# A GRU over table rows: SyncE fetches one block of each turn with one-row DMAs, ring of 14 steps

## The diff under test

SyncE, which before had nothing to do between the last store of the table and the store of the result, fetches one block (step 5 of the ring, block 3) of every turn; GpSimd leaves that block out. GpSimd multiplies the row numbers of those blocks by 1,536, SyncE stores them to HBM and loads them back onto one partition, and then, for each turn, loads 32 of them at a time into registers and issues one DMA of one row for each. TensorE waits for that block on a count of its own. The ring has 14 steps, so there are 13 full turns and a rest of 6 steps (11 and 12 before). The softmax at the end works in place, without two of its buffers.

```diff
-RING = 16
+RING = 14
+SLOW_STEP = 5
+SLOW_BLOCK = 3
+BATCH_ROWS = 32
...
+    slow_rows = nc.dram_tensor("slow_rows", [TURNS + 1, P], I32, kind="Internal").ap()
+    ROW_BYTES = 4 * GATES
+    table_bytes = table.rearrange("r n -> (r n)").unsqueeze(0).bitcast(U8)
...
+        slow_offsets = sb("slow_offsets", [P, TURNS + 1], I32)
+        slow_line = sb("slow_line", [1, (TURNS + 1) * P], I32)
...
 # SyncE, after its stores of the table
+                sp.wait_ge(s_offsets, 1)
+                sp.dma_start(slow_rows.rearrange("n p -> p n"), slow_offsets[:, :]).then_inc(s_slow_rows, 16)
+            sp.wait_ge(s_slow_rows, 16)
+            sp.dma_start(slow_line[:, :], slow_rows.rearrange("n p -> (n p)").unsqueeze(0)
+                         ).then_inc(s_slow_line, 16)
+            for q in range(AHEAD):
+                sp.wait_ge(s_store[q], 16 * table_stores(q))
+            sp.wait_ge(s_padrow, 16 * 2)
+            sp.wait_ge(s_slow_line, 16)
+            slot = ring_rows(SLOW_STEP, SLOW_BLOCK).bitcast(U8)
+
+            def slow_block(turn):
+                for first in range(0, P, BATCH_ROWS):
+                    _, offset = nc.values_load_multi_w_load_instructions(
+                        slow_line[0:1, bass.ds(turn * P + first, BATCH_ROWS)], engines=[sp.engine],
+                        min_val=0, max_val=(ITEMS + P) * ROW_BYTES,
...
+                    if first == 0:
+
+                        if isinstance(turn, int):
+                            sp.wait_ge(s_slot[SLOW_STEP][SLOW_BLOCK], 16)
+                        else:
+                            sp.wait_ge(s_free[1], (turn - 1) * RING + SLOW_STEP + 1)
+                    for i in range(BATCH_ROWS):
+                        p = first + i
+                        sp.dma_start(slot[p:p + 1, :], table_bytes[:, bass.ds(offset[i], ROW_BYTES)]
+                                     ).then_inc(s_slow, 16)
+
+            slow_block(0)
+            with sp.Fori(1, TURNS + 1) as turn:
+                slow_block(turn)
...
 # GpSimd
+            pool.tensor_scalar(slow_offsets[:, :], row_f[:, SLOW_BLOCK, RAW + SLOW_STEP:STEPS:RING],
+                               float(ROW_BYTES), None, ALU.mult).then_inc(s_offsets, 1)
...
                     for k in CHAINS[c]:
+                        if (s, k) == (SLOW_STEP, SLOW_BLOCK):
+                            continue
...
 # TensorE, transpose_rows
-                        if n == 0:
+                        if n == 0 and (s, k) == (SLOW_STEP, SLOW_BLOCK):
+                            pe.wait_ge(s_slow, (turn + 1) * (P * 16))
+                        elif n == 0:
                             pe.wait_ge(s_slot[s][k], turn * 16 + (32 if s < RAW else 16))
```

More of the change, by code:

```diff
@@ L8 @@
 I32 = mybir.dt.int32
+U8 = mybir.dt.uint8
 ALU = mybir.AluOpType
@@ L49, in gru @@
     LEFT = STEPS - RAW - TURNS * RING
+    assert SLOW_STEP < min(RAW, LEFT)
     BOTH = range(len(CHAINS))
@@ L126, in gru @@
         logits = sb("logits", [P, BLOCKS, CLASSES])
-        shifted = sb("shifted", [P, BLOCKS, CLASSES])
         exps = sb("exps", [P, BLOCKS, CLASSES])
-        probs = sb("probs", [P, BLOCKS, CLASSES])
         top = sb("top", [P, BLOCKS])
@@ L168, in gru @@
         s_slot = [[sem(f"slot{s}_block{k}_gathered") for k in range(BLOCKS)] for s in range(RING)]
+        s_offsets = sem("slow_offsets_ready")
+        s_slow_rows = sem("slow_offsets_stored")
+        s_slow_line = sem("slow_offsets_on_one_partition")
+        s_slow = sem("slow_rows_fetched")
         s_x = per_chain("x_turned")
@@ L194, in over_table_steps, with table_stores @@
             one_turn(TURNS, LEFT)
+        def table_stores(q):
+            return len(range(q, GROUPS, AHEAD)) + (3 if q == GROUPS % AHEAD else 0)
         def columns(i):
@@ L230, in _ @@
             sp.dma_start(table[ITEMS + 1:ITEMS + 1 + P, :], last[:, 2, :]).then_inc(s_last, 16)
+            with nc.allow_non_contiguous_dma("a column of row offsets for each turn, written once"):
+                sp.wait_ge(s_offsets, 1)
[13 more added lines that the diff above has]
+                        min_val=0, max_val=(ITEMS + P) * ROW_BYTES,
+                        skip_runtime_bounds_check_because="row numbers are clamped where they are made")
+                    if first == 0:
[10 more added lines that the diff above has]
+                slow_block(turn)
             sp.wait_ge(s_prob, 1)
-            sp.dma_start(out.rearrange("(k p) n -> p k n", p=P), probs[:, :, :]).then_inc(s_out, 16)
+            sp.dma_start(out.rearrange("(k p) n -> p k n", p=P), exps[:, :, :]).then_inc(s_out, 16)
             sp.wait_ge(s_out, 16)
@@ L273, in _ @@
             pool.wait_ge(s_idx, 7)
+            pool.tensor_scalar(slow_offsets[:, :], row_f[:, SLOW_BLOCK, RAW + SLOW_STEP:STEPS:RING],
+                               float(ROW_BYTES), None, ALU.mult).then_inc(s_offsets, 1)
             pool.tensor_copy(row_table[:, :, :], row_f.rearrange("p k t -> p t k")).then_inc(s_idx, 1)
             pool.wait_ge(s_idx, 8)
+            pool.wait_ge(s_offsets, 1)
             pool.wait_ge(s_pins, 2)
@@ L289, in _ @@
             for q in range(AHEAD):
-                stores = len(range(q, GROUPS, AHEAD)) + (3 if q == GROUPS % AHEAD else 0)
-                pool.wait_ge(s_store[q], 16 * stores)
+                pool.wait_ge(s_store[q], 16 * table_stores(q))
             for t in range(RAW, STEPS):
@@ L509, in _ @@
             act.wait_ge(s_soft, 3)
-            act.activation(exps[:, :, :], shifted[:, :, :], ACT.Exp).then_inc(s_exp, 1)
+            act.activation(exps[:, :, :], logits[:, :, :], ACT.Exp).then_inc(s_exp, 1)
         @block.vector
@@ L594, in _ @@
             dve.wait_ge(s_soft, 2)
-            dve.tensor_tensor(shifted[:, :, :], logits[:, :, :],
+            dve.tensor_tensor(logits[:, :, :], logits[:, :, :],
                               top[:, :].unsqueeze(2).to_broadcast([P, BLOCKS, CLASSES]), ALU.subtract
@@ L602, in _ @@
             dve.wait_ge(s_soft, 5)
-            dve.tensor_tensor(probs[:, :, :], exps[:, :, :],
+            dve.tensor_tensor(exps[:, :, :], exps[:, :, :],
                               inv_total[:, :].unsqueeze(2).to_broadcast([P, BLOCKS, CLASSES]), ALU.mult
```

## The computation

```python
def step(h, inp):
    x_t, m_t = inp                       # x = emb[item_seq]; m = item_seq != 0
    mx = x_t @ W + b_i
    mh = h @ U + b_r
    z = jax.nn.sigmoid(mx[:, :D] + mh[:, :D])
    r = jax.nn.sigmoid(mx[:, D:2 * D] + mh[:, D:2 * D])
    hh = jnp.tanh(mx[:, 2 * D:] + r * mh[:, 2 * D:])
    h_new = z * h + (1.0 - z) * hh
    h = jnp.where(m_t[:, None], h_new, h)
...
logits = h_last @ Wout + bout
return jax.nn.softmax(logits, axis=-1)
```

## The kernel as it stood

| | |
|---|---|
| median of 3 runs | 1055.27 us |
| the profiled execution, its own time | 1056.77 us |
| its span | 1055.0 us |
| busy: TensorE, VectorE, GpSimd, ScalarE | 972.0, 796.6, 779.7, 599.3 us |
| L302, GpSimd's gathers of table rows | 752, 712.7 us busy, mean 948 ns, 229.3 us idle before them |
| chain that ended last | PE 47%, POOL 34%, issue 12%, DMA 3% |
| DMA queue q0 (GpSimd's) | 151.05 MB, 50.3% of 16 engines' span |
| median from issue to landing of a table gather | 3.0 us |

### Profiler output for the unedited kernel

How to read it: one execution, slowest core, us unless ns; L and a number is a source line. 1 busy time by engine, 2 the same in 40 slices (tenths; PEclk the granted TensorE clock), 3 DMA queues, 4 the chain that set the end, 5 groups by cost and what they waited for, 6 DMA issues and landing times.

```text
span 1055.0 us, 16268 instructions
## 1 busy us (share of the span) xinstructions
PE 972.0 (92%) x5201; PEld 754.8 (72%) x5201; DVE 796.6 (76%) x2074; ACT 599.3 (57%) x1292; POOL 779.7 (74%) x820
## 2 busy tenths in 40 slices
PE   6999999999999999999999888888888888888886
PEld 4556888777777777777777666666666666666664
DVE  3444668888888888888888777777777777777776
ACT  2334555666666666666666555555555555555554
POOL 6677777777777777777777777777777777777773
PEclk9999999999999999999999999999999999999999
DMA  9997555555555555555555555555555555555553
GB/s 356 411 370 271 159 158 158 158 158 157 157 157 157 157 157 159 156 156 157 158 157 157 158 158 156 157 157 157 157 157 157 157 158 157 157 157 158 157 158 95
DMA packets 59444, 184.75 MB, mean 175 GB/s; under 512 B 14830, under 2 KB 16408, under 8 KB 59416
## 3 DMA queue, kind: packets, MB, share of 16 engines
q0 software_dynamic: 49664, 151.05, 50.3%
q1 hardware_dynamic: 8356, 32.47, 7.7%
q10 hardware_dynamic: 1396, 0.91, 0.3%
HBM read 158.30 MB, written 26.07 MB: 175 GB/s over the span
## 4 chain that ended last, share of the span: by engine, by line
PE 47%; POOL 34%; issue 12%; DMA 3%; DVE 2%; ACT 1%; SPq 0%; POOLq 0%; DVEq 0%; ACTq 0%
POOL arena L302 34%; PE bank L387 12%; PE bank L393 8%; PE bank L389 8%; PE bank L375 7%; PE bank L318 5%; PE bank L381 3%; DMA rows<-turned 1%; PE bank L358 1%; PE bank L363 1%; PE bank L359 1%; PE bank L323 1%; DVE h L554 1%; ACT cand L491 1%; DVE rh L549 1%
## 5 line engine op out<-in xcount | busy, mean ns | idle before, releaser
L302 POOL DMA_INDIRECT arena<-table,row_table x752 | 712.7, 948 | 229.3 <-issue 225.0
L489 ACT ACTIVATE bank<-bank,b_gates 128x256 f32<-128x256 f32 x400 | 179.7, 449 | 251.1 <-PE bank L393 251.1
L375 PE MATMUL bank<-ident,arena 128*128 128x128 f32 x1504 | 265.3, 279 | 60.4 <-DMA arena<-table,row_table 60.3
L375 PEld LDWEIGHTS bank<-ident,arena 128*128 128x128 f32 x1504 | 184.8, 141 | 141.2 <-DMA arena<-table,row_table 103.4
L564 DVE SCALAR_TENSOR_TENSOR bank<-bank,cand 128x256 f32<-128x256 f32 x400 | 173.1, 433 | 122.5 <-ACT cand L491 120.9
L387 PE MATMUL bank<-h,U_sb 128*128 128x256 f32 x800 | 258.8, 405 | 0.9 <-DVE h L554 0.9
L491 ACT ACTIVATE cand<-pre,bi 128x256 f32<-128x256 f32 x400 | 204.0, 510 | 85.7 <-DVE pre L558 85.7
L549 DVE SCALAR_TENSOR_TENSOR rh<-bank,br,r 128x256 f32<-128x256 f32 x400 | 193.6, 484 | 71.2 <-ACT r L487 69.1
L393 PE MATMUL bank<-h,U_sb 128*128 128x256 f32 x800 | 240.2, 382 | 0.0
L389 PE MATMUL bank<-h,U_sb 128*128 128x256 f32 x800 | 237.9, 379 | 0.0
L487 ACT ACTIVATE r<-bank,b_gates 128x256 f32<-128x256 f32 x400 | 190.2, 475 | 45.9 <-PE bank L387 42.5
(11 more groups left out here) (57 smaller groups left out, 236.7 us busy)
## 6 DMA issues: line engine op xcount, KB each, us to landing
table<-proj SPq DMA_DIRECT2D x24, 768.0 KB, 5.4
arena<-table,row_table POOLq DMA_INDIRECT x752, 3.0
arena<-in_L_rec_emb SPq DMA_DIRECT2D x12, 512.0 KB, 10.3
rows<-turned SPq DMA_DIRECT2D x12, 512.0 KB, 10.4
raw<-rows,row_table POOLq DMA_INDIRECT x48, 5.1
seq<-in_r_item_seq ACTq DMA_DIRECT2D x1, 400.0 KB, 10.4
table<-proj SPq DMA_DIRECT2D x2, 192.0 KB
out_probs<-probs SPq DMA_DIRECT2D x1, 200.0 KB, 2.6
```

What stands on the lines that cost most here:

```text
L302: pool.indirect_dma_start(ring_rows(s, k), None, table, bass.IndirectOffsetOnAxis(row_table[:, t, k:k + 1], 0)).then_inc(s_slot[s][k], 16)
L375: pe.matmul(dst[:, i * P:(i + 1) * P], ring_row(s, k, g), ident[:, :], start=(i == 0), stop=False, is_transpose=True, skip_group_check=True)
L489: act.activation(update_sum[c], update_sum[c], ACT.Sigmoid, bias=b_gates[:, 0:1]).then_inc(s_z[c], 1)
```

## Expected

The prediction took the second half to be bound by GpSimd issuing gathers: 1055.3 - 17.5 (14 gathers fewer) + 1 (shorter ring) = about 1038.5 us, range 1034 to 1180.

## Timing with the edit

Change in run time: -1.2%.

The changed kernel took 1042.6 us (median of 4 runs, 1041.42 to 1044.85) against 1055.46 us (4 runs, 1055.12 to 1055.97): 12.9 us less, a ratio of 0.9877 with a 95% interval of 0.9865 to 0.9890. The profiled execution is the slowest of the four, 1044.85 us, with a span of 1043.0 us.

What follows compares the result with a forecast made beforehand.

Steps and rivals of the forecast that it cites:

- a SyncE that can't keep up: SyncE's block fetch: 80 us a block instead of 69, 13 periods adding some 143 us, about 1180 us; slower overall had 0.34.
- The main cause of the gain: Second half: GpSimd issuing gathers sets the pace, about 1.252 us a gather and 5.01 us for the four of a step.
- SyncE keeps up: SyncE's block fetch: 128 DMAs and register loads, 41 to 66 us by earlier issues, probably just fit into 68.9 us.
- The danger of 0.1 us a register: SyncE's register loading: 0.1 us on top of a 0.51 us issue would make 78 us a block.
- TensorE can follow: TensorE after 580 us: some 94 steps hold about 0.66 us of slack each, 62 us in all.
- the whole of 14 x 1.252 = 17.5 us: GpSimd's gathers: taking 14 of 752 away saves 17.5 us.
- GpSimd gathers throughout from the start of the table phase, so its count of gathers sets the end: From the table phase on: GpSimd's number of gathers fixes the end time; 14 fewer save 17.5 us.
- 1 us for the shorter ring: Ring of 14 instead of 16: can hold GpSimd back once, when it first comes round; 1 us allowed.

## Review

### Why the forecast held, and where its sum was off

The forecast was 1038.5 us, in a range of 1034 to 1180; 1042.6 us were measured. The range was wide because it also covered a SyncE that can't keep up, so that the time lies in it says little; the figure itself is 4.1 us off. The main cause of the gain is the one forecast: the second half is paced by GpSimd issuing gathers at 1.25 us each, and the change takes 14 of 752 away from it. Letting GpSimd gather those 14 blocks again, into a tile that nobody reads, with everything else of the change in place, took 15.4 us back (1057.98 us). The ring of 14 steps alone did nothing (1055.39 against 1055.32 us).

**SyncE keeps up.** The forecast put its DMAs at 41 to 66 us a block by the issues of 0.32 and 0.51 us seen before, with the price of the register loads unknown, and said that it probably just fits into 68.9 us. It took 50.2 us a block, register loads included, and stood still for 194 us in all until TensorE released the block. The turn that it must fit is shorter than the forecast's in the first half, 61.2 us, so the upper end of 66 us would not have fitted there. The danger of 0.1 us a register was not there: a load of 32 took 2.04 us. The 1,792 one-row DMAs also cost the other engines nothing: with nobody fetching the block the kernel took 1039.65 us, and with SyncE fetching it, but storing the offsets a little later, 1039.65 us too.

**TensorE can follow.** Right: the gain came through, and from 600 to 700 us TensorE was busy for 95.04 us, against 87.86 us with the ring of 14 alone. But the forecast took the whole of 14 x 1.252 = 17.5 us, as if GpSimd set the time up to its last gather. With nobody fetching the block only 15.74 us were gained over the ring alone. In those two traces a gather that landed late (4.1 and 4.2 us after its issue; the median is 3.0), with 8 and 7 gathers behind it, is where GpSimd leaves the chain of waits; 13 of the 14 come before it, 16.25 us.

**The step that failed** is the one that read "GpSimd gathers throughout from the start of the table phase, so its count of gathers sets the end": the moment at which it begins counts just as much, and the sum had no term for it. In its place stood 1 us for the shorter ring, which alone cost nothing; by luck that 1 us made up for most of the gather that didn't count. SyncE's store of the row offsets, 1,792 writes of 4 bytes, was issued right behind the last stores of the table; GpSimd's first table gather, which waits for the landing of those stores, moved from 99.44 to 102.86 us, and as GpSimd has no slack afterwards, the delay came out at the end. Issuing the same store behind the landing of the table brought the first gather back to 99.81 us and the kernel to 1039.65 us, 2.95 us less than the change as it stands.

So, from the kernel with the ring of 14 alone, 1055.39 - 16.25 (13 gathers that count) + 3.02 (first gather at 102.86 instead of 99.84 us) = 1042.2 us, against 1042.6 us measured; the 0.4 us between is well within the spread of the change's runs (1041.42 to 1044.85), and the 102.86 us is known from one of them only.

It was the news of the landing that came late, not the data: the last data packet of the table's stores ended at 98.80 us in the changed kernel and at 98.70 us with the ring alone, the last increment of their semaphore came at 102.60 and 99.06 us. The Trainium skill, page "DMA: Bandwidth & Descriptors", section "Queues, rings and completion order", says that a DMA's semaphore increment is a strongly ordered write, which lands only after every earlier write of the same DMA engine, whichever queue it came from. These times agree with it. But with the store moved, gathers of GpSimd's own queue beside it landed 6.1 to 12.7 us after issue instead of about 3.0, and there the data was late too: from 101 to 109 us 38 of their data packets started, against 288 with the ring alone. So queueing in the engines has a part, and no run here parts it from the rule.

The profiled execution of the changed kernel, the slowest of its four, lost a little more: its chain of waits (start us, us, what) passes through a gather that took 5.07 us to land, after which TensorE had under three steps left.

```profile
1015.86 5.07 DMA arena<-table,row_table
1020.93 0.04 issue
1020.97 0.69 PE bank L431 x2
```

TensorE had just stood idle for 2.35 us, and its granted clock fell to the lower level, 1.2 GHz, for 3.4 us; from 1020 to 1025 us the mean is 0.66 (the third figure from the end of the row), where the kernel with the store moved and the one with nobody fetching the block have 1.00. The two transposes at 1020.97 us took 0.69 us, not 0.44 us, and from them to the end it took 22.0 us, against 20.6 us with the store moved.

```profile
1020.00:1025.00 5.00, 4.03 (x16) 3.35 (x17) 1.30 (x4) 0.93 (x3) 3.78 (x5) 0.66 0.56 160
```

Whether the other three executions had this too isn't known.

### What to carry to other kernels

When one engine's instruction count sets the pace, a few of its instructions can go to an idle engine even at a far worse price: 50.2 us of SyncE for 1.25 us of GpSimd is a gain as long as it fits into the shortest turn. For an engine without slack ask two more questions: when does it start now, and up to which of its instructions does it still set the end. A setup transfer made of tiny writes belongs where nobody waits for what is in flight beside it.

### What the runs showed of the hardware

A store of 7 KB in 1,792 pieces of 4 bytes took 10.9 us to land. The semaphore of table stores issued just before it came 3.8 us after their last data packet, instead of 0.4 us; when it was issued behind the table's landing, gathers of another queue issued just after it landed after 6.1 to 12.7 us instead of 3.0. One-row DMAs whose address comes from a register are issued by SyncE at 0.225 us each with 0.029 us for a move, and 32 registers are loaded from one partition in 2.04 us.

In all five traces with a ring of 14 the gather on which the end hangs landed after 4.1 to 5.1 us instead of 3.0. In each of them the DMA records hold one packet of 16,384 bytes of the kind "instruction" within 3 us of that gather's issue (at 1014.4 us with nobody fetching the block, at 1030.4 us with the ring alone). The kernel before has such a pair as well, a packet at 1018.0 us and a landing of 4.43 us, but earlier in its last gathers. That the one delays the other was not tried.
